# A two-layer transformer block on one core: the steps of a head at which the next head's projection units run

### What is the reference?

```python
q = (x @ wq).reshape(B, T, H, Dh)
c_kv = x @ w_down
kv_up = (c_kv @ w_up).reshape(B, T, H, 2 * Dh)
k, v = (kv_up[..., :Dh], kv_up[..., Dh:])
q = _apply_rope(q, 0)
k = _apply_rope(k, 0)
scores = jnp.einsum('bqhd,bkhd->bhqk', q, k) * scale
scores = jnp.where(causal[None, None, :, :], scores, jnp.float32(-jnp.inf))
attn = jax.nn.softmax(scores, axis=-1)
out = jnp.einsum('bhqk,bkhd->bqhd', attn, v).reshape(B, T, H * Dh)
return out @ wo
```

### What was edited?

The four units run at steps 1, 3, 5 and 7 of a head instead of steps 0, 2, 5 and 7. The steps of the products, sums, roundings and subtractions that follow a unit are counted from its step, so those of units 0 and 1 move by one step too.

```diff
-        UNIT_STEPS = (0, 2, 5, 7)
+        UNIT_STEPS = (1, 3, 5, 7)
```

### Where does the old version spend its time?

The page is one execution under the profiler, slowest core; times in us unless marked ns, Lnnn a source line. Parts: engine busy times, 40 slices in busy tenths (PEclk is TensorE's granted clock), DMA queues, the critical chain, the costliest instruction groups (busy, mean ns, idle before and its releaser), DMA issues. The chain is left out here.

```text
span 916.0 us, 15624 instructions
## 1 busy us (share of the span) xinstructions
PE 772.4 (84%) x5216; PEld 656.9 (72%) x5216; DVE 555.4 (61%) x1293; ACT 368.9 (40%) x798; POOL 372.4 (41%) x369
## 2 busy tenths in 40 slices
PE   3758999999999999999989575998197976999996
PEld 1446888888888888889979452676056774888885
DVE  4357676666676667767456556774843854444544
ACT  1335565555555555556533122222163214222221
POOL 0066666667666666766400002120110213353531
PEclk9779999999999999999999875999589995999998
DMA  8000000000000000000000461892201000212101
GB/s 321 17 10 10 10 10 9 9 9 9 9 1 8 9 9 9 9 1 1 1 2 1 144 207 51 285 296 84 89 1 64 1 1 2 74 41 60 40 26 46
DMA packets 23289, 45.35 MB, mean 50 GB/s; under 512 B 4304, under 2 KB 15952, under 8 KB 22608
## 3 DMA queue, kind: packets, MB, share of 16 engines
q1 hardware_dynamic: 22480, 42.71, 14.4%
q0 software_dynamic: 768, 2.10, 0.9%
HBM read 42.70 MB, written 2.10 MB: 49 GB/s over the span
## 5 line engine op out<-in xcount | busy, mean ns | idle before, releaser
L463 PE MATMUL o_ps<-wv_t,ckv 128*128 128x128 f32 x1152 | 149.8, 275 | 0.5 <-DVE outT L527 0.5
L619 POOL TENSOR_SCALAR probs<-probs,rinv 128x128 f32<-128x128 f32 (+7 forms) x128 | 96.1, 751 | 124.6 <-DVE rinv L512 124.0
L463 PEld LDWEIGHTS o_ps<-wv_t,ckv 128*128 128x128 f32 x1152 | 138.7, 192 | 2.1 <-issue 0.6
L578 ACT ACTIVATE probs<-s_ps,nmax 128x128 f32<-128x128 f32 (+7 forms) x128 | 94.8, 741 | 31.0 <-DVE nmax L519 31.0
L565 ACT ACTIVATE wv_t<-t_ps 128x512 f32<-128x512 f32 (+3 forms) x128 | 65.7, 513 | 94.5 <-PE t_ps L453 94.4
L519 DVE CUSTOM_DVE_ANT_0 s_ps<-s_ps,mask_w 128x128 f32<-128x128 f32 (+7 forms) x128 | 96.9, 757 | 10.7 <-PE s_ps L440 7.5
L453 PE MATMUL t_ps<-ident,probs 128*128 128x128 f32 x576 | 84.7, 274 | 4.7 <-POOL probs L619 2.1
L610 POOL TENSOR_TENSOR qk_lo<-ckvT,qk_hi 128x512 fp32r<-128x512 f32 x64 | 82.3, 1286 | 8.8 <-ACT qk_hi L544 7.6
L600 POOL TENSOR_TENSOR ckvT<-hT 128x512 f32<-128x512 f32 x64 | 82.3, 1285 | 2.5 <-DVE hT L500 2.5
L453 PEld LDWEIGHTS t_ps<-ident,probs 128*128 128x128 f32 x576 | 68.0, 140 | 19.9 <-POOL probs L619 9.9
L440 PE MATMUL s_ps<-qk_hi 128*128 128x256 f32 (+2 forms) x192 | 76.2, 397 | 3.1 <-ACT wo L591 3.0
(11 more groups left out here) (280 smaller groups left out, 1900.5 us busy)
## 6 DMA issues: line engine op xcount, KB each, us to landing
e_up<-in_w_up SPq DMA_DIRECT2D x16, 768.0 KB, 5.1
e_dn<-in_w_dn SPq DMA_DIRECT2D x16, 384.0 KB, 6.3
wu<-in_w_up SPq DMA_DIRECT2D x14, 320.0 KB, 3.0
wo<-in_wo_p SPq DMA_DIRECT2D x1, 2048.0 KB, 10.6
w_qk<-in_wq_split SPq DMA_DIRECT2D x16, 128.0 KB, 2.2
wd<-in_w_dn SPq DMA_DIRECT2D x14, 128.0 KB, 2.1
wmod<-in_L_wmod SPq DMA_DIRECT2D x1, 1536.0 KB, 6.6
wmod<-in_wmod_p SPq DMA_DIRECT2D x1, 1536.0 KB, 7.0
```

Of the source, the lines that this page charges most:

```text
L463: mm = pe.matmul(o_ps[:, 0:P], ckv[:, kb, :], probsT[tv % 2][:, kb, :], start=(kb == 0), stop=(kb == tv))
L578: act.activation(out, view, ACT.Exp, bias=nmax[:, i % 4:i % 4 + 1], scale=-1.0, accum_out=rowsum[:, i % 4:i % 4 + 1]).then_inc(exp_done, 1)
L619: pool.tensor_scalar(p, p, rinv[:, t1 % 4:t1 % 4 + 1], 1.0, ALU.mult, ALU.mult).then_inc(norm_done, 1)
```

### How fast was the old version?

| | |
|---|---|
| time, median of 3 runs | 919.61 us (919.21 to 920.99) |
| profiled execution, its own time | 917.79 us |
| its span | 916.0 us |
| TensorE (PE) busy | 772.4 us, 84% |
| VectorE (DVE) busy | 555.4 us, 61% |
| ScalarE (ACT) busy | 368.9 us, 40% |
| GpSimd (POOL) busy | 372.4 us, 41% |
| one head in the middle of the loop, from the scores of its step 1 to those of the next head's | 24.90 us (265.72 to 290.62) |

### Did it help?

New time over old: 0.9766, so faster.

The changed kernel takes 897.38 us (median of 4 runs, 896.66 to 900.17) against 919.41 us (918.01 to 920.99) for the kernel before in the same rounds: a ratio of 0.9766, 95% interval 0.9739 to 0.9792, or 22.0 us less. The profiled execution took 897.16 us and its span is 895.3 us, against 917.79 and 916.0 us.

A forecast was written before the change was run, and what follows sets the result against it. TensorE was taken to set the pace in the loop over heads. From 919.6 us, 22.1 us of waits were taken away and 2.1 us given back, making 899.6 us; predicted 899.5 us, range 894 to 909 us.

The forecast's parts named there:

- The prediction's main step: TensorE, a head's first unit at step 1: 2.02 us of transposes and values plus about 0.44 us of scores cover 1.58 us.
- 14 waits of 1.58 us taken away: TensorE at step 0, heads 2 to 15, whose first unit follows a rotation at step 7: 22.1 us saved.
- 0.15 us per head given back: Estimated net loss per head on average from later handovers of the values' bank: 14 x 0.15 = 2.1 us.
- The first head, put at nothing in the forecast: Head 1's units follow no rotation at step 7, so no wait was counted for them.
- the 0.18 us at step 4: Existing TensorE wait near step 3, expected to grow by about 0.2 us as VectorE's two 0.69 us products delay the values' bank.
- its 0.2 and 0.1 us: Values' bank: about 0.2 us more wait near step 3, some 0.1 us for two handovers at steps 0 and 2.
- The danger named: VectorE and GpSimd, in order, lag; TensorE waits 2.1 us per head instead of 1.58: about 927 us; chance of slower 0.05.

### Why was the prediction right?

**The main cause.** The gain is a wait of TensorE that is no longer there. A unit is a group of matmuls that computes a part of the next head's queries or keys, and all four units write one projection bank, which VectorE empties by three products. Before, the unit of step 7 and the next head's unit of step 0 used that bank a single step apart; the second stood on TensorE for 1.58 us per head until VectorE had done the third product of the first, and ready transposes of the probabilities and products with the values queued behind it. With the units at steps 1, 3, 5 and 7 every pair is two steps apart, the third product ends 1.13 us before the bank is asked for again, and a head falls from 24.83 to 23.35 us, on average over twelve heads. That is 12 x 1.48 = 17.7 us; the first head with the seam behind it gives 3.9 us more and the last heads 0.4 us, so that the attention ends 22.0 us earlier. The kernel went from 919.41 to 897.38 us.

**That it is the distance, and not a more even load,** is shown by runs with other steps. At 0, 2, 4 and 6, where the queries' first unit stays at step 0 but the last unit is two steps ahead of it, the wait went as well (894.03 us). Moving only the unit from 5 to 4 left it whole (22.9 us in 15 waits, of 23.2). At 0, 2, 5 and 6 it moved to step 6, between the two neighbours (0.88 us). Releasing the bank 0.32 us earlier, with the steps of before, cut the wait by 0.32 us and the time by 5.3 us. The other engines matter too, though: with the unit of step 0 put behind the ready work on TensorE alone, its wait went, but the kernel gained only 3.5 us, since the values then waited 0.73 us for VectorE and the transposes of step 4 0.52 us for GpSimd, whose steps had stayed.

**The prediction's main step,** that 2.5 us of work put ahead of the unit would cover the 1.58 us of waiting, held: there is no idle time before the unit at step 1.

**The sum.** Forecast were 14 waits of 1.58 us taken away, 22.1 us in all, and 0.15 us per head given back, 2.1 us in all, which made 899.5 us; measured were 897.38 us. The count was right for the seams between heads: the trace of before has 15 such waits with 23.2 us in the attention, and one of them is in the first head at step 2, for which the change has one of 0.83 us at step 3. The first head, put at nothing in the forecast, gained as well.

The net per head was forecast at 1.58 - 0.15 = 1.43 us and is 1.48 us, but that is in part luck, as both of its terms were too small. From start to start, over one head of each trace (245.12 to 269.93 us before, 232.49 to 255.83 us after), 2.14 us are gained: 1.69 us of gap and 0.09 us in the unit's first matmuls at step 0, and 0.36 us at step 4, where the transposes had waited for GpSimd's division. Given back are 0.67 us: at step 4 the values start 0.42 us later behind their transposes and take 0.07 us longer, and at step 2 it is 0.10 and 0.08 us. The forecast took the 0.18 us at step 4 for a wait for the values' bank that would grow by 0.2 us. In fact that wait was the transposes' and went, and a new one of 0.31 us came at the values, for the reason forecast: VectorE does two products before the copy that frees their bank. Nor did the forecast say why its 0.2 and 0.1 us came to 0.15 us net.

The wait's column understates the gap: before, scores were issued 0.12 us apart up to 260.40, and the next matmul came at 262.21, a gap of 262.21 - 260.40 - 0.12 = 1.69 us where 1.54 us are listed.

**Behind the attention the granted clock differs between executions.** In the two traces, 22.0 us gained in the attention became 20.7 us of span, because the granted clock was 0.96 instead of 1.00 over the output projection and the same 336 matmuls were busy 42.06 instead of 40.57 us. This is not peculiar to the change. Nine of the twelve traces of this case have it, with 41.9 to 43.2 us, and among them is that of a kernel slower than the one before (units at steps 0, 3, 5 and 7, 42.06 us). The kernel before was traced once, so whether its other executions have it is not known; by the medians the gain is 22.0 us, as in the attention. What sets it off stays open: in both kernels TensorE waits the same 3.17 us ahead of these matmuls.

**The danger named, that VectorE and GpSimd fall behind around steps 2 to 4 and TensorE waits there by 2.1 us per head,** did not come with this change, where 0.31 us are listed. Something like it came with half of it. With only the queries' unit moved (steps 1, 2, 5, 7) the kernel took 930.1 us against 920.9 before: a wait of 0.68 us between the neighbours at steps 1 and 2, and 0.59 us for ScalarE's copies later in the head. With only the keys' unit moved (0, 3, 5, 7) it took 925.4 us, as the wait at step 0 stayed and one of 0.36 us at the values' bank joined it. Neither half gains; together they give 22.0 us.

The Trainium skill, in Perfetto Trace Analysis, section Optimization Strategy, states that a gap repeating on the engine that should be saturated can mean that buffer space for the next tile is lacking. This case agrees: 1.58 us per head on one projection bank. The runs add that more space was not needed; another order of the units took the gap away. No run tried a second bank.

### What carries over to other kernels?

Where units share one buffer and wait for it in an engine's own order, count the work that stands between two users of it, and around the seam of the loop too: steps 0, 2, 5 and 7 look spread, but 7 and 0 are neighbours. Move all the units of the ring together: each half of this change made the kernel slower, and steps 0, 2, 4 and 6 left no listed wait of TensorE from 150 to 425 us, and 22.90 us per head. Taking away a small last wait by reordering one engine can delay what that engine does next: with VectorE's copy of the values put ahead of its two products at step 3, the changed kernel became 6.6 us slower. Read a releaser's name against the kernel, too: the wait at step 4 was put down to a copy that the transposes do not wait for.

### What did the runs show of the hardware?

The granted clock of the same stretch of a kernel differs between executions. With steps 0, 2, 4 and 6 it was 0.74 in one trace and 0.87 in another over the 13 us from 441 to 454 us; in the changed kernel it was 0.87 in both of its traces over 447 to 460, and in the kernel before 1.00 over 469 to 482, behind the same 3.17 us of waiting. In the first microseconds of that stretch the changed kernel's matmuls of 256 columns start 0.21 us apart and later 0.12 us: the lower level of 1.2 GHz and the upper of 2.4 GHz.

The Trainium skill, in TensorE: Matmul & The Clock Gate, Part 1, states that how many matmuls run at the lower level at the start of a kernel varies between its runs. The two traces with steps 0, 2, 4 and 6 show the like in a later stretch, with their 0.74 and 0.87.
